# Decoder layer on 8 cores: a third expert chunk split in the last attention turns, last output projections by tile, later normalised rows on ScalarE

## The edit

A third chunk of expert weights, chunk 2, is split in the last turns: ACT rounds it in a place of its own beside the tiles still in use, and POOL subtracts all three of its parts there; the splits of chunks 0 and 1 on POOL come a turn earlier, and one rounding of chunk 1 and that of the router's weights on ACT move to the next turn. Each output projection waits for its own tile alone; the first tile of step 14 stands before the last values on PE, and both tiles of step 15 are accumulated in banks of their own, so that DVE adds the sums of the steps before earlier. The least value of the last batch's first tile is taken before the last projection ends. For batches 1 to 3 the normalised rows are computed on ACT, as scale times x plus a shift that POOL prepares, in place of DVE.

```diff
...
+TURN_CHUNKS = EARLY_CHUNKS + 1
...
-    low_on_dve = {(c, DOWN) for c in range(EARLY_CHUNKS, CHUNKS)} | {(4, UP)}
+    low_on_dve = {(c, DOWN) for c in range(TURN_CHUNKS, CHUNKS)} | {(4, UP)}
...
-        high_late = sb(ctx, "high_late", [P, CHUNKS - EARLY_CHUNKS, CHUNK_W], F32R)
+
+        sb(ctx, "up_to_xn", [P, 2 * len(OUTS) * 1024 + 2 * T + 2 * W - END_CHUNKS * CHUNK_W], F32)
+        high_turned = sb(ctx, "high_turned", [P, CHUNK_W], F32R)
+        high_late = sb(ctx, "high_late", [P, CHUNKS - TURN_CHUNKS, CHUNK_W], F32R)
...
-        last_ps = score_ps[:, 0, 0:C]
+        last_ps = [proj_ps[:, 0, 0:C], score_ps[:, 0, 0:C]]
...
         def high_chunk(c):
-            return high_early[:, c, :] if c < EARLY_CHUNKS else high_late[:, c - EARLY_CHUNKS, :]
+            if c < EARLY_CHUNKS:
+                return high_early[:, c, :]
+            return high_turned[:] if c < TURN_CHUNKS else high_late[:, c - TURN_CHUNKS, :]
...
-                def project_out(s):
+                def project_out(s, *tiles):
                     if not 0 <= s < STEPS:
                         return
                     b, g = s // HK, s % HK
 
-                    pe.wait_ge(o_lo_done, 2 * s + 2)
                     pe.wait_ge(weight_lo, split_no[f"wo{g}"] + 1)
                     if g == 0:
 
                         wait(pe, x1_done, b)
                     wh, wl = w_piece(f"wo{g}", 0), w_piece(f"wo{g}", 1)
-                    for t in range(TPB):
-
-                        own_bank = s == STEPS - 1 and t == TPB - 1
-                        dst = last_ps if own_bank else acc_ps[:, t, :]
+                    for t in tiles:
+
+                        pe.wait_ge(o_lo_done, 2 * s + t + 1)
+                        own_bank = s == STEPS - 1
+                        dst = last_ps[t] if own_bank else acc_ps[:, t, :]
                         for h in range(REP):
                             hs = slice(h * W, (h + 1) * W)
                             last = mm3(dst, (o_hi[:, s % 2, t, hs], o_lo[:, s % 2, t, hs]), (wh[:, h, :], wl[:, h, :]),
-                                       h == 0 and (own_bank or g == 0 and t == 0), g == HK - 1 and h == REP - 1, skip=True)
-                        if s == STEPS - 1 and t == TPB - 2:
+                                       h == 0 and (own_bank or g == 0 and t == 0), h == REP - 1 and (own_bank or g == HK - 1), skip=True)
+                        if own_bank and t == 0:
                             last.then_inc(first_out, 1)
-                    last.then_inc(out_proj, 1)
+                    if t == TPB - 1:
+                        last.then_inc(out_proj, 1)
 
                 def key(s):
                     if 0 <= s < STEPS:
...
                 value(0, 0)
                 value(0, 1)
                 scores(0, 2)
-                for turn in range(20):
+                for turn in range(18):
                     if turn >= 1:
                         scores(turn, 0)
                     if turn >= 1:
                         scores(turn, 1)
                     if turn >= 2:
                         normed(turn + 2, 0)
-                    project_out(turn - 4)
+                    project_out(turn - 4, 0, 1)
                     if turn == 0:
                         scores(0, 3)
                     if turn >= 3:
@@ -652,12 +662,18 @@
                     key(turn + 2)
                     query(turn + 2, 0)
                     transposes(turn - 1, 1)
+                    if turn == 17:
+                        project_out(14, 0)
                     values(turn - 2, 1)
                     transposes(turn - 1, 2)
                     query(turn + 2, 1)
                     if turn + 2 == CTX_AFTER:
                         ctx_spread()
 
+
+                project_out(14, 1)
+                project_out(15, 0)
+                project_out(15, 1)
 
                 def keep_warm(times):
 
...
+                def first_norm(s):
+
+                    if s % HK or not 0 <= s < STEPS:
+                        return
+                    b = s // HK
+                    act.wait_ge(shift_ready, b)
+
+                    act.wait_ge(proj_full, unit_no[("X", b - 1, TPB - 1)] + 1)
+                    for t in range(TPB):
+                        n = TPB * b + t
+                        nc.scalar.activation(xn[:, t, :], x_res[:, n, :], ACT.Identity, bias=shift[:, n:n + 1],
+                                             scale=rstd[:, n:n + 1]).then_inc(xn_ready, 1)
+
                 def key_high(s):
 
                     if not 0 <= s < STEPS:
...
                         act.wait_ge(proj_full, len(unit_no))
+                    elif c < TURN_CHUNKS:
+
+                        act.wait_ge(rope_done, 3 * STEPS)
                     else:
 
                         act.wait_ge(out_proj, STEPS)
...
                     if turn >= 3:
                         value(turn + 1, 0)
                     o_half(turn - 2, 0)
+                    if turn == 17:
+                        high_of_chunk(2, GATE, UP)
                     if turn >= 3:
                         value(turn + 1, 1)
                     pt_half(turn - 1, 0)
+                    if turn == 16:
+                        high_of_chunk(1, GATE)
+                        act.wait_ge(late_loaded, 80)
+                        nc.scalar.activation(router_hi[:], router_raw[:], ACT.Copy).then_inc(router_high, 1)
+                    if turn >= 1:
+                        first_norm(turn + 3)
                     if turn == 3:
                         split_piece("wo1")
                     if turn >= 1:
...
-                        high_of_chunk(1, GATE)
-                        act.wait_ge(late_loaded, 80)
-                        nc.scalar.activation(router_hi[:], router_raw[:], ACT.Copy).then_inc(router_high, 1)
                     if turn == 16:
                         high_of_chunk(1, UP, DOWN)
+                high_of_chunk(2, DOWN)
 
                 def silu(c):
                     act.wait_ge(gate_full, c + 1)
...
-                for c in range(EARLY_CHUNKS, EARLY_CHUNKS + MIDDLE_CHUNKS + 1):
+                for c in range(TURN_CHUNKS, EARLY_CHUNKS + MIDDLE_CHUNKS + 1):
                     high_of_chunk(c, GATE, UP, DOWN)
...
                             last = add(n, acc_ps[:, n % TPB, :])
                     else:
 
+                        dve.wait_ge(out_proj, STEPS - 1)
+                        n = TILES - 1
+                        for t in range(TPB):
+                            last = nc.vector.tensor_tensor(x_res[:, TILES - TPB + t, :], acc_ps[:, t, :],
+                                                           x_res[:, TILES - TPB + t, :], ALU.add)
+                        link(dve, dve_chain, dve_links, last)
                         dve.wait_ge(first_out, 1)
-                        n = TILES - 1
-                        add(n - 1, acc_ps[:, TPB - 2, :])
-                        link(dve, dve_chain, dve_links, nc.vector.tensor_tensor(
-                            x_res[:, n, :], acc_ps[:, TPB - 1, :], x_res[:, n, :], ALU.add))
+                        link(dve, dve_chain, dve_links, add(n - 1, last_ps[0]))
                         nc.vector.bn_stats(stats_two[:, n - 1, :], x_res[:, n - 1, :])
+                        nc.vector.tensor_reduce(row_least[:, n - 1:n], x_res[:, n - 1, :], AX.X, ALU.min)
                         dve.wait_ge(out_proj, STEPS)
-                        last = add(n, last_ps)
+                        last = add(n, last_ps[1])
                     last.then_inc(x1_done, 1)
 
                 def first_stats(s):
...
+                    if b:
+                        nc.vector.tensor_scalar(minus_mean[:, ts], mean_var[:, ts, 0], -1.0, None, ALU.mult)
                     nc.vector.tensor_scalar(mean_var[:, ts, 1], mean_var[:, ts, 1], LN_EPS, None,
                                             ALU.add).then_inc(var_ready, 1)
 
-                def first_norm(s):
-                    if s % HK or not 0 <= s < STEPS:
-                        return
-                    b = s // HK
-                    dve.wait_ge(rstd_ready, b + 1)
-                    if b:
-
-                        dve.wait_ge(proj_full, unit_no[("X", b - 1, TPB - 1)] + 1)
+                def first_norm():
+
+                    dve.wait_ge(rstd_ready, 1)
                     for t in range(TPB):
-                        n = TPB * b + t
-                        nc.vector.tensor_scalar(xn[:, t, :], x_res[:, n, :], mean_var[:, n, 0:1], rstd[:, n:n + 1],
+                        nc.vector.tensor_scalar(xn[:, t, :], x_res[:, t, :], mean_var[:, t, 0:1], rstd[:, t:t + 1],
                                                 ALU.subtract, ALU.mult).then_inc(xn_ready, 1)
 
                 def second_stats(s):
...
                     dve.wait_ge(x1_done, b + 1)
-                    ts = slice(TPB * b, TPB * (b + 1))
+                    ts = slice(TPB * b if b < B - 1 else TILES - 1, TPB * (b + 1))
```

(24 more changed lines are left out.)

## The program it belongs to

```python
def attn(x, q_kernel, k_kernel, v_kernel, out_kernel):   # 16 heads, 4 key heads, D = 128
    q, k, v = x @ q_kernel, x @ k_kernel, x @ v_kernel    # by heads
    q, k = rope(q), rope(k)
    # blocks of 128 rows see their own block and the one before, through a window mask
    probs = softmax(where(mask, q @ k.T / sqrt(D), -1e30))
    return (probs @ v) @ out_kernel

def xattn(x, ctx, bias):                 # both operands rounded to fp8 by one scale for the tensor
    return fp8(x) @ fp8(ctx) + bias

def ffn(x, router_w, gate_w, up_w, down_w):   # 32 experts of width 96, the 4 largest by row
    w_tok = shares(top4(softmax(x @ router_w.T)))
    return sum(w_tok[e] * ((silu(x @ gate_w[e].T) * (x @ up_w[e].T)) @ down_w[e].T) for e in range(32))

x = x + attn(layernorm(x))
x = x + xattn(layernorm(x), ctx, bias)
x = x + ffn(layernorm(x))
```

## Baseline

| | us |
|---|---|
| median of 3 runs | 293.28 (293.19 to 295.74) |
| the profiled execution, its own time | 294.56 |
| its span on the slowest core | 292.8 |
| busy over the span: PE, DVE, ACT, POOL | 264.6, 246.0, 213.1, 191.6 |
| busy from 20 to 100 us (80 us): PE, DVE, ACT, POOL | 70.8, 75.0, 67.9, 60.9 |
| busy from 100 to 200 us (100 us): PE, DVE, ACT, POOL | 97.0, 95.5, 82.3, 71.6 |
| busy from 260 to 280 us (20 us): PE, DVE, ACT, POOL | 18.6, 17.9, 10.1, 19.6 |

### Its profile

How to read it: one execution, slowest core, us unless ns; L and a number is a source line. 1 busy time by engine, 2 the same in 40 slices (tenths; PEclk the granted TensorE clock), 3 DMA queues, 4 the chain that set the end, 5 groups by cost and what they waited for, 6 DMA issues and landing times.

```text
span 292.8 us, 5660 instructions; the slowest of 8 cores (288.5 to 292.8 us)
## 1 busy us (share of the span) xinstructions
PE 264.6 (90%) x1831; PEld 239.3 (82%) x1831; DVE 246.0 (84%) x652; ACT 213.1 (73%) x552; POOL 191.6 (65%) x156
## 2 busy tenths in 40 slices
PE   5868677999999989999989999999999978798986
PEld 2567666888998979999978899999999867587975
DVE  2569969999989999899999998998988645569993
ACT  1477586999998789697667978797969744856421
POOL 0147577856799785588796583867654595149980
PEclk9998889999999999999999999999999999999999
DMA  6994402000020000000044000000192001920000
GB/s 168 268 253 129 137 8 72 2 0 3 1 75 0 2 0 1 2 1 2 0 122 204 0 3 0 3 0 2 24 351 113 2 0 28 346 112 0 0 2 20
DMA packets 4781, 17.99 MB, mean 61 GB/s; under 512 B 912, under 2 KB 1808, under 8 KB 3600
## 3 DMA queue, kind: packets, MB, share of 16 engines
q1 hardware_dynamic: 4752, 17.63, 18.8%
HBM read 17.50 MB, written 0.13 MB: 60 GB/s over the span
## 4 chain that ended last, share of the span: by engine, by line
PE 47%; DVE 25%; POOL 8%; issue 7%; ACT 6%; DMA 4%; POOLq 1%; DVEq 0%; ACTq 0%
PE proj_ps L469 13%; PE acc_ps L469 10%; PE o_ps L469 8%; PE score_ps L469 5%; PE pt_ps L535 4%; POOL low_end L405 4%; POOL low_middle L405 4%; DVE q_rot L1007 3%; DMA raw_end<-expert_in 3%; DVE q_rot L990 3%; PE score_ps L522 3%; DVE pt_lo L964 2%; DVE xn L1102 2%; DVE o_lo L964 2%; DVE probs L1026 2%
## 5 line engine op out<-in xcount | busy, mean ns | idle before, releaser
L798 ACT ACTIVATE probs<-probs,row_max 128x128 f32<-128x128 f32 (+1 forms) x128 | 57.2, 450 | 11.9 <-DVE row_max L1026 11.1
L1436 POOL TENSOR_TENSOR probs<-probs,row_inv 128x512 f32<-128x512 f32 (+1 forms) x32 | 48.1, 1504 | 13.2 <-DVE row_inv L1049 13.2
L1409 POOL TENSOR_TENSOR swap<-swap,sin_sb 128x512 f32<-128x512 f32 x32 | 46.5, 1454 | 13.9 <-ACT swap L771 13.7
L469 PE MATMUL proj_ps<-xnt_hi,proj_hi 128*128 128x256 f32 x160 | 49.4, 309 | 4.9 <-DVE q_rot L990 2.3
L469 PE MATMUL proj_ps<-xnt_hi,proj_lo 128*128 128x256 f32 x160 | 46.9, 293 | 0.0
L469 PE MATMUL proj_ps<-xnt_lo,proj_hi 128*128 128x256 f32 x160 | 46.9, 293 | 0.0
L1007 DVE TENSOR_TENSOR q_rot<-q_rot,swap 128x512 f32<-128x512 f32 x32 | 38.9, 1215 | 0.0
L469 PEld LDWEIGHTS proj_ps<-xnt_hi,proj_hi 128*128 128x128 f32 x160 | 32.5, 203 | 7.1 <-DVE q_rot L990 2.7
L469 PE MATMUL acc_ps<-out_hi,o_hi 128*128 128x256 f32 x124 | 35.0, 282 | 0.0
L469 PE MATMUL acc_ps<-out_lo,o_hi 128*128 128x256 f32 x124 | 34.6, 279 | 0.0
L469 PE MATMUL acc_ps<-out_hi,o_lo 128*128 128x256 f32 x124 | 34.6, 279 | 0.0
(11 more groups left out here) (211 smaller groups left out, 827.9 us busy)
## 6 DMA issues: line engine op xcount, KB each, us to landing
raw_middle<-expert_in SPq DMA_DIRECT2D x3, 1152.0 KB, 10.6
raw_end<-expert_in SPq DMA_DIRECT2D x3, 1152.0 KB, 10.3
raw_early<-expert_in SPq DMA_DIRECT2D x2, 1152.0 KB, 9.1
stage<-wq_in SPq DMA_DIRECT2D x4, 512.0 KB, 4.6
stage<-wo_in SPq DMA_DIRECT2D x4, 512.0 KB, 4.4
x_res<-x_in SPq DMA_DIRECT2D x4, 256.0 KB, 6.6
ctx_raw<-ctx_in SPq DMA_DIRECT2D x1, 1024.0 KB, 8.9
stage<-wk_in SPq DMA_DIRECT2D x1, 512.0 KB, 6.2
```

The source lines that it names most:

```text
L469: last = nc.tensor.matmul(dst, a, b_, start=start and n == 0, stop=stop and n == 2, skip_group_check=skip)
L798: last = nc.scalar.activation(p, p, ACT.Exp, bias=row_max[:, s % 2, h, blk:blk + 1], scale=-1.0, accum_out=row_sum[:, s % 2, h, blk:blk + 1])
L1409: nc.gpsimd.tensor_tensor(v, v, sin_sb[:].unsqueeze(1).to_broadcast([P, 2, T]), ALU.mult).then_inc(rope_sin, 1)
L1436: nc.gpsimd.tensor_tensor(p, p, inv, ALU.mult).then_inc(prob_norm, 1)
```

## On the chip

New time over old: 0.9839, so faster.

The changed kernel took 289.49 us (median of 4 runs, 288.59 to 290.63) against 293.91 us for the kernel before on the same chips (4 runs): a ratio of 0.9839, with a 95% interval of 0.9805 to 0.9873. That is 4.4 us less. The profiled execution took 289.99 us with spans of 282.9 to 288.2 us on its cores, where the kernel before had 288.5 to 292.8 us; the median core's span went from 290.6 to 284.7 us, which is 5.9 us less and more than the 4.6 us of the slowest core.

The account below looks back on a forecast made before the run. PE and DVE were taken as almost always busy in the attention, POOL as the bound of the expert part, with PE next. Terms 1.0 + 1.4 + 0.5 + 2.1 = 5.0 us took 293.3 to 288.3 us, range 285.0 to 291.5.

Parts of the forecast that it names:

- The gap between the last values: Between the last two values products: twelve output projection products fill PE's wait for the bank's split, 1.4 us less.
- Roundings taken off ACT's path in the turns before: In the turns before the last values products: fewer roundings in ACT's path give perhaps 0.5 us more.
- Normalisations moved to ACT: Attention turns: six of eight normalisations leave DVE, about 6.4 us of its time, of which 1 us counts as gained.
- GpSimd's two subtractions in the expert part: Expert part: two of POOL's eleven subtractions, some 4.3 us, come earlier; 2.1 us is gained before PE bounds.
- The way to slower: Last turns: POOL's earlier subtractions delay probabilities by 2 x 2.1 us, chunk 2's the scale; near 296 us; slower: chance 0.04.

## Review

### Why the prediction was right, and in which steps it was not

The forecast was 288.3 us, 5.0 us less in four terms, with a range of 285.0 to 291.5 us, and the time fell by 4.4 us (293.91 to 289.49 us, a ratio of 0.9839 with an interval of 0.9805 to 0.9873). The main cause is that waits of TensorE went away in three stretches: for VectorE's normalisations in the attention (1.6 us), for the split of the only bank into high and low parts between the last two values products (1.3 us), and for GpSimd's subtractions in the expert part (3.0 us on a core with its full clock). Built alone, the normalised rows on ScalarE, the output projections by tile and the early split of chunk 2 gave 0.9926, 0.9943 and 0.9959 of the time; their product is 0.9829, which within the intervals is the 0.9839 of the whole. That the total came out within 0.6 us of the forecast is in part luck: two terms were too small, by 0.6 and 0.9 us, one was 0.5 us for nothing, and the slowest core, which the forecast did not treat apart, kept 1.6 us less than the terms add up to.

**The gap between the last values, forecast at 1.4 us: right.** PE waited there for a rounding on ACT and a subtraction on DVE, 0.61 + 0.70 us and steps. Twelve output products of 0.118 us each now stand in it, and the load of the last chunks is issued 1.3 us earlier. With the output projections by tile built alone, the stretch from the last normalisation of probabilities to that load went from 17.5 to 16.2 us.

**Roundings taken off ACT's path in the turns before, forecast at 0.5 us: wrong, it was nothing.** They did stand in the chain that ended last. But with only the early splits of chunks 0 to 2 built, which is the part that moves them, the stretch from the last normalisation of probabilities to the load stayed at 17.6 us against 17.5. A chain follows the last releaser at each step, and the path that comes next is not shown beside it. Before, the roundings on ACT were the last thing ahead of the values product of step 14's second block. With them out of the way, PE's own queue and then the split of the bank were, and that product began no sooner: 3.2 us after the start of the last normalisation of probabilities (229.63 - 226.4 us), against 3.3 us before (231.46 - 228.2 us; slowest core of each):

```profile
231.46 1.63 PE o_ps L469 x6
```

POOL's earlier subtractions did not take back what the roundings gave: in the kernel with the early splits alone, the chain ahead of that product is again PE's own products and the split, with no POOL in it (slowest core, from 224.4 to 229.9 us).

**Normalisations moved to ACT, forecast at 1.0 us: mis-sized, the attention gave 1.6 us.** The forecast spread 6.4 us of DVE time over the turns and guessed how much of it PE would feel. The 6.4 us are six times the median of all eight normalisations; the six that moved took about 7.5 us together. The trace of the kernel before has most of the loss in one place. In batch 1 the two normalisations hold DVE for 3.3 us in one go (start us, us, engine, what; DVE and then POOL on the slowest core):

```profile
45.02 1.98 DVE L1102 TENSOR_SCALAR xn<-x_res,mean_var,rstd 128x256 f32<-128x256 f32 x1
```

```profile
46.92 1.35 DVE L1102 TENSOR_SCALAR xn<-x_res,mean_var,rstd 128x256 f32<-128x256 f32 x1
```

```profile
44.50 2.35 POOL L1436 TENSOR_TENSOR probs<-probs,row_inv 128x1024 f32<-128x1024 f32 x1
46.81 1.31 POOL L1409 TENSOR_TENSOR swap<-swap,sin_sb 128x512 f32<-128x512 f32 x1
```

Each ends 0.15 us after the POOL instruction that ran when it began (47.00 after 46.85, 48.27 after 48.12), while the same instruction takes 0.40 us with POOL out of the way. The Trainium skill, SBUF — State Buffer, section Who interferes with whom, says that a `tensor_scalar` can take the pair of ports that DVE shares with GpSimd, and that whoever issues first has the pair for the whole instruction while the other blocks fully. By that rule a normalisation on DVE costs what is left of POOL's instruction, and the trace agrees in that both ends follow POOL's. Why only 0.15 us, and not the whole 0.40 us, comes after POOL's end is open. Behind the two, in DVE's order, stands the low part of the transposed probabilities, and PE waited 2.0 us for it, once, on each of the eight cores:

```profile
PE pt_ps L535 <- DVE pt_lo L964: 2.0, 1, 2.0
```

With the normalisations on ACT, at 0.59 us each, this wait is gone. With them moved and nothing else changed, the time from the first to the last score product went from 196.3 to 194.4 us (median of the cores), and the other stretches stayed. Timed from the first score product to the starts of POOL's normalisations of probabilities, that kernel is 1.4 us ahead right after these two, 2.1 us after the pair of batch 2, which had held DVE for 2.9 us, and 1.9 us at the end. So batch 1 is most of the gain and not all of it.

**GpSimd's two subtractions in the expert part, forecast at 2.1 us: the mechanism right, the term too small.** GpSimd did set the pace, and TensorE was the next limit, with one wait for VectorE left. The forecast took what PE's products waited for POOL, 1.1 + 1.0 us. The stretch from the third layer norm to the final addition went from 35.0 to 32.0 us on cores with their full clock. The weight loads ahead of those products tell it better: they waited 2.1 + 1.6 = 3.7 us for POOL before, and 0.9 us for DVE after, which is 2.8 us less. The longest single wait was 0.8 us of the loads and 0.5 us of the products behind them, so the products' idle time, which a matmul still running shortens, leaves part of the wait out. That POOL and not DVE was the limit was run: with the two subtractions put back behind the shares and DVE's own relief of one kept, the stretch was 34.3 us, and the weight loads waited 2.1 + 1.0 = 3.1 us for POOL (core 1). So 2.3 us are POOL's two subtractions. For the other 0.7 us the forecast had no term: POOL's eleven subtractions took 24.1 us before and 23.4 to 23.5 us in that run, on every core. DVE's one subtraction fewer beside them is the likely reason, which no run shows by itself.

**What the forecast did not have: the slowest core kept less than the others.** On three of the eight cores of the profiled execution the granted clock fell to half, from 2.4 to 1.2 GHz (0.50 from 256 to 258 us on core 1), as the first chunk's products began, and there the stretch took 33.7 to 33.9 us. On core 0, whose clock stayed up, and on core 1, these are the busy times around that point (us from the span's start, then PE, PEld, DVE, ACT and POOL busy, granted clock, DMA share, GB/s):

```profile
239.30:250.30 11.00, 8.02 (x38) 5.29 (x37) 6.84 (x28) 6.92 (x10) 2.14 (x5) 1.00 0.84 322
250.30:256.30 6.00, 6.00 (x38) 5.91 (x38) 4.33 (x20) 3.52 (x7) 3.00 (x2) 1.00 0.01 3
```

```profile
243.00:254.00 11.00, 8.03 (x38) 5.29 (x37) 6.84 (x28) 6.92 (x10) 2.12 (x5) 1.00 0.81 297
254.00:260.00 6.00, 6.00 (x29) 6.00 (x29) 3.14 (x15) 2.66 (x5) 3.01 (x2) 0.72 0.12 47
```

PE had done the same in the 11 us before, and in the 6 us after core 1 ran 29 products where core 0 ran 38. The kernel before had such falls too, on core 3 for one (granted 0.50 from 254 to 256 us), and its stretch was 35.0 us all the same: PE was waiting for POOL, and the slow products fitted into the wait. Once POOL is no longer the limit, PE's clock is. So the sum, 1.6 us of the attention, 1.3 of the gap, 0.1 between the load and the third layer norm and 3.0 of the experts at full clock, which is 6.0 us, is close to what the median core's span lost (5.9 us), and the time, which is the slowest core's, got 4.4.

The clock is not the whole of that difference in one execution. Core 1, the slowest, also began its first score product late, at 26.7 us, while core 7, with the same fall but a start at 23.2 us, ended at 284.2 us, below the median. Over the executions of each kernel the slowest core's span stood 2.2 us above the median core's before (mean of 25), 3.2 us with the whole change (4) and 2.8 us with the early split of chunk 2 alone (10), but 1.5 and 2.1 us (10 and 9) with either of the other two parts alone. So the slowest core falls back by a further 0.6 to 1.0 us where POOL no longer sets the pace.

**The way to slower did not come.** It was that POOL's earlier subtractions would hold back the normalisation of the last probabilities by 4.2 us and that chunk 2's would delay the scale. POOL in the changed kernel (start us, us, engine, what, and idle time before with its releaser):

```profile
220.98 3.65 POOL L414 TENSOR_TENSOR low_early<-raw_early,high_early 128x768 fp32r<-128x768 f32 x2
225.42 2.90 POOL L1472 TENSOR_TENSOR probs<-probs,row_inv 128x512 f32<-128x512 f32 x2 [0.79 <-DVE row_inv L1087]
...
237.94 5.47 POOL L414 TENSOR_TENSOR low_middle<-raw_middle,high_turned 128x768 fp32r<-128x768 f32 x3
244.10 0.69 POOL L1493 TENSOR_TENSOR rstd_two<-var_two,minus_half 128x2 f32<-128x2 f32 x1 [0.69 <-DVE var_two L1157]
```

The subtractions ended 0.79 us before the normalisation could start, and chunk 2's 0.69 us before the last root of the scale. Both fit, with under a microsecond to spare.

### What to carry to other kernels

Size a wait of TensorE by its weight loads as well as by its products, since the idle time of the products alone showed 2.1 us of a wait that was worth 3.0, where the loads showed 3.7. Look for moved work as single events in the stretch, not as a share of an engine's busy time: two instructions of 3.3 us in one go were 1.4 us of the 1.9 that the attention lost by all six. Compare the length of a run of the same instructions between kernels: POOL's eleven subtractions were 0.7 us shorter with the same work to do. Where the metric is the slowest of several cores, list the stretches core by core, because a limit that is taken away can bring out another, here PE's clock, that only some cores meet.

### What was not expected of the hardware

The granted clock fell to half for 3 to 4 us on some cores and not on others, after work of PE that was the same to the count of instructions (38 products, 8.02 and 8.03 us busy in 11 us). It cost the core 1.7 to 2.3 us of the expert part when PE was the limit (33.7 to 34.3 us against 32.0, in the changed kernel and with the early split of chunk 2 alone), and nothing in the kernel before, where POOL was (34.9 and 35.0 us on the two cores that had it). What decides which core it meets is open.

A `tensor_scalar` of 128x256 fp32 on VectorE, 0.40 us by itself, took 1.35 and 1.98 us when it began beside a `tensor_tensor` of GpSimd, and ended 0.15 us after that one both times.
